# Macaron block on eight cores: order of the attention weight loads, and the last tile's sums in PSUM with its store in parts

## The diff under test

Two things. The order of the weight loads on GpSimd's queue goes from qk0, v0, qk1, qk2, v1, qk3 to qk0, qk1, v0, qk2, qk3, v1. And for the last f2 tile the sum with "s" is made on TensorE: each part of the row gets its own product and the shared one into the same bank (eight matmuls), the first half with 512 columns, the second half as two quarters of 256 columns in two banks. VectorE adds each part once, and the store goes out as a half and two quarters, on the queues of SyncE, ScalarE and SyncE.

```diff
+            def last_tile(kind, t):
+                wait_turned(kind, t)
+                lhs = lnf[:, RING_AT[kind, t] % RING]
+                for what, (w, at), c0, c1 in (("r", (ws, 4), 0, 512), ("i", (wd, 0), 0, 256),
+                                              ("s", (wd, 0), 256, 512)):
+                    d = (kind, t, what)
+                    empty_bank(d)
+                    for i in range(4):
+                        te.matmul(bank(d)[:, 0:c1 - c0], lhs[:, at + i, :], w[:, i, c0:c1],
+                                  start=i == 0, stop=False)
+                    if what == "r":
+                        te.wait_ge(s_xp, XP_AT[kind, t])
+                    for i in range(4):
+                        mm = te.matmul(bank(d)[:, 0:c1 - c0], lhs[:, 8 + i, :], wr[:, i, c0:c1],
+                                       start=False, stop=i == 3)
+                    mm.then_inc(s_piece, 1)
...
             sc.wait_ge(s_last, 2)
-            sc.dma_start(out=y_out[1920:2048, 512:1024], in_=xs(15)[:, 512:1024]).then_inc(s_y[15], 16)
+            sc.dma_start(out=y_out[1920:2048, 512:768], in_=xs(15)[:, 512:768]).then_inc(s_y[15], 16)
...
-                else:
-                    for h in range(2):
-                        v.tensor_tensor(x2[:, h], bank(d), x2[:, h], ADD).then_inc(s_last, 1)
+            def add_last(kind, t):
+                v.wait_ge(s_b3, t + 1)
+                for what, c0, c1 in (("r", 0, 512), ("i", 512, 768), ("s", 768, 1024)):
+                    v.wait_ge(s_piece, PIECE_AT[kind, t, what] + 1)
+                    v.tensor_tensor(xs(t)[:, c0:c1], bank((kind, t, what))[:, 0:c1 - c0],
+                                    xs(t)[:, c0:c1], ADD).then_inc(s_last, 1)
...
             add_bias("n1", 0)
+            load_qk(1)
+            shift_scale("n1", 2)
             load_v(0)
-            shift_scale("n1", 2)
-            load_qk(1)
             add_bias("n1", 1)
...
             load_qk(2)
             shift_scale("n2", 2)
+            load_qk(3)
             load_v(1)
-            load_qk(3)
...
             sync.wait_ge(s_last, 1)
             sync.dma_start(out=y_out[1920:2048, 0:512], in_=xs(15)[:, 0:512]).then_inc(s_y[15], 16)
+            sync.wait_ge(s_last, 3)
+            sync.dma_start(out=y_out[1920:2048, 768:1024],
+                           in_=xs(15)[:, 768:1024]).then_inc(s_y[15], 16)
```

More of the change, by code:

```diff
@@ L84 @@
             ADDED["w", _d[1]] = _ad
+    elif _d[:2] == ("f2", NT - 1):
+        pass
     elif _d[2] == "r":
@@ L371, in ffn_piece @@
                 mm.then_inc(s_piece, 1)
+            def last_tile(kind, t):
[14 more added lines that the diff above has]
+                    mm.then_inc(s_piece, 1)
             def ffn_tile(kind, t):
+                if (kind, t) == ("f2", NT - 1):
+                    last_tile(kind, t)
+                    return
                 wait_turned(kind, t)
@@ L848, in add_both @@
                     mean_of("n2", t)
-                elif t < NT - 1:
+                else:
                     v.tensor_tensor(x2, both, x2, ADD).then_inc(s_add, 1)
-                else:
-                    for h in range(2):
-                        v.tensor_tensor(x2[:, h], bank(d), x2[:, h], ADD).then_inc(s_last, 1)
+            def add_last(kind, t):
[4 more added lines that the diff above has]
+                                    xs(t)[:, c0:c1], ADD).then_inc(s_last, 1)
             def add_out(t):
@@ L997, in _ @@
                 for kind, t in FFN_D[b]:
+                    if (kind, t) == ("f2", NT - 1):
+                        add_last(kind, t)
+                        continue
                     add_parts(kind, t)
@@ L1210, in _ @@
             sync.dma_start(out=y_out[1920:2048, 0:512], in_=xs(15)[:, 0:512]).then_inc(s_y[15], 16)
+            sync.wait_ge(s_last, 3)
+            sync.dma_start(out=y_out[1920:2048, 768:1024],
+                           in_=xs(15)[:, 768:1024]).then_inc(s_y[15], 16)
             for t in range(NT):
-                sync.wait_ge(s_y[t], 16 if t < NT - 1 else 32)
+                sync.wait_ge(s_y[t], 16 if t < NT - 1 else 48)
     return nc
```

## What the kernel has to compute

```python
# x: (8, 2048, 1024) fp32; ffn is a complex linear layer on the halves of a row
def ffn(x):                      # W_real, W_imag: 512x512, unfolded from tensor-train factors
    xr, xi = split(x, 2, axis=-1)
    return concat([xr @ W_real.T - xi @ W_imag.T + b_r,
                   xr @ W_imag.T + xi @ W_real.T + b_i], axis=-1)
x = x + 0.5 * ffn(layernorm(x))
x = x + attn(layernorm(x))       # 16 heads of 64; causal softmax in chunks of 64 tokens,
                                 # plus a sigmoid gate on prefix sums of chunk means; then W_out
x = x + 0.5 * ffn(layernorm(x))
```

## The kernel as it stood

| what | value |
|---|---|
| median of 3 runs | 368.04 us (367.5 to 370.93) |
| time of the profiled execution | 366.9 us |
| its span, slowest core (all cores) | 365.4 us (364.5 to 365.4) |
| granted TensorE clock of the cores | 0.988 to 1.0 |
| TensorE matmul busy | 341.3 us, 93% |
| VectorE, ScalarE, GpSimd busy | 246.3 (67%), 190.0 (52%), 204.2 us (56%) |
| chain that ended last | TensorE 77%, DMA 10%, VectorE 5% |

### Profiler output for the unedited kernel

The page is one execution under the profiler, slowest core; times in us unless marked ns, Lnnn a source line. Parts: engine busy times, 40 slices in busy tenths (PEclk is TensorE's granted clock), DMA queues, the critical chain, the costliest instruction groups (busy, mean ns, idle before and its releaser), DMA issues.

```text
span 365.4 us, 8506 instructions; the slowest of 8 cores (364.5 to 365.4 us)
## 1 busy us (share of the span) xinstructions
PE 341.3 (93%) x2749; PEld 163.4 (45%) x2792; DVE 246.3 (67%) x437; ACT 190.0 (52%) x371; POOL 204.2 (56%) x158
## 2 busy tenths in 40 slices
PE   4597899899999999999999999999999999999995
PEld 3454644344443444444444444445444444445442
DVE  3986587478777664578759675488456564685886
ACT  1885355445671476748700456758802667544450
POOL 3796169828188269766362065954480565930293
PEclk9999999999999999999999999999999999999999
DMA  6999999999444034432494022225344131324147
GB/s 175 285 200 162 147 145 167 171 148 222 150 79 96 2 73 109 111 58 59 118 225 150 0 45 57 60 44 90 60 114 172 31 57 32 74 44 174 31 80 294
DMA packets 79371, 41.23 MB, mean 113 GB/s; under 512 B 60384, under 2 KB 74976, under 8 KB 79328
## 3 DMA queue, kind: packets, MB, share of 16 engines
q1 hardware_dynamic: 63680, 28.72, 35.2%
q0 software_dynamic: 15504, 11.70, 21.9%
q10 hardware_dynamic: 144, 0.26, 0.2%
HBM read 26.16 MB, written 8.39 MB: 95 GB/s over the span
## 4 chain that ended last, share of the span: by engine, by line
PE 77%; DMA 10%; DVE 5%; issue 3%; POOL 3%; ACT 1%; DVEq 0%; SPq 0%; POOLq 0%; ACTq 0%
PE D L370 20%; PE D L392 15%; PE D L422 13%; PE D L411 13%; PE D L403 12%; DMA wqk<-w_qk 8%; POOL x_sb L1029 2%; DMA x_sb<-x_in 2%; DVE x_sb L832 1%; POOL stage L1024 1%; PE SS L443 1%; PE PVt L443 1%; DVE x_sb L850 1%; DVE ws L890 1%; PE PVt L465 1%
## 5 line engine op out<-in xcount | busy, mean ns | idle before, releaser
L1029 POOL TENSOR_TENSOR x_sb<-x_sb,bias_sb 128x1024 f32<-128x1024 f32 x32 | 75.2, 2352 | 21.1 <-ACT stage L672 17.6
L1024 POOL TENSOR_SCALAR stage<-x_sb,negm,rstd 128x1024 bf16<-128x1024 f32 x40 | 47.6, 1192 | 55.3 <-ACT rstd L651 55.1
L1044 POOL TENSOR_TENSOR P<-P,smr 128x512 bf16<-128x512 bf16 x32 | 33.3, 1042 | 67.7 <-DVE smr L921 67.7
L422 PE MATMUL D<-wv,ln2t 128*128 128x512 bf16 x251 | 59.4, 379 | 0.4 <-issue 0.2
L403 PE MATMUL D<-ln2t,wqk 128*128 128x512 bf16 x230 | 55.7, 379 | 1.9 <-DMA wqk<-w_qk 1.1
L411 PE MATMUL D<-ln2t,wqk 128*128 128x512 bf16 x232 | 55.2, 380 | 1.3 <-issue 1.3
L392 PE MATMUL D<-wo,qT 128*128 128x512 bf16 x248 | 54.8, 379 | 1.5 <-issue 0.7
L736 ACT CAST qT<-D 128x512 bf16<-128x512 f32 x32 | 18.5, 577 | 54.7 <-PE D L403 50.0
L392 PEld LDWEIGHTS D<-wo,qT 128*128 128x128 bf16 x256 | 24.8, 98 | 30.0 <-issue 0.5
L422 PEld LDWEIGHTS D<-wv,ln2t 128*128 128x128 bf16 x256 | 24.7, 98 | 29.4
L743 ACT CAST kT<-D 128x512 bf16<-128x512 f32 x32 | 18.7, 585 | 35.7 <-PE D L411 34.5
(11 more groups left out here) (121 smaller groups left out, 467.6 us busy)
## 6 DMA issues: line engine op xcount, KB each, us to landing
y_out<-x_sb SPq DMA_DIRECT2D x15, 512.0 KB, 3.1
x_sb<-x_in SPq DMA_DIRECT2D x10, 512.0 KB, 10.6
wqk<-w_qk POOLq DMA_DIRECT2D x4, 1024.0 KB, 23.1
x_sb<-x_in POOLq DMA_DIRECT2D x6, 512.0 KB, 5.9
wv<-w_v POOLq DMA_DIRECT2D x2, 1024.0 KB, 20.9
wo<-w_out POOLq DMA_DIRECT2D x4, 512.0 KB, 21.4
bias_sb<-bias_in SPq DMA_DIRECT2D x1, 512.0 KB, 9.0
PT<-P SPq DMA_TRANSPOSE x32, 2.5
```

The costliest lines, as they stand in the source:

```text
L422: mm = te.matmul(bank(d), ln2t[:, i, i4 * 128:i4 * 128 + 128], wv[:, i, half * 512:half * 512 + 512], start=i == 0, stop=i == 7)
L1024: g.tensor_scalar(stage[:, k % 3, :], xs(t), negm[:, m:m + 1], rstd[:, m:m + 1], ADD, MULT).then_inc(s_n[which], 1)
L1029: g.tensor_tensor(xs(t), xs(t), bias_sb[:], ADD).then_inc(s_b1 if which == "n1" else s_b3, 1)
L1044: g.tensor_tensor(p3, p3, smr[:, u % 2].unsqueeze(2).broadcast_to((128, 8, 64)), MULT).then_inc(s_pn, 1)
```

## Forecast, written ahead of the run

TensorE was taken to bound the kernel, 93% busy and 77% of the chain that ended last. Loads 1.1 us plus tail 0.6 us made 1.7 us, from 368.0 to about 366.2 us, range 364.7 to 368.0.

## On the chip

New time over old: 1.0353, so slower.

| | before | changed |
|---|---|---|
| median | 367.81 us (367.5 to 370.93) | 382.77 us |
| ratio, 95% interval | | 1.0353 (1.0244 to 1.0462) |
| spans of the profiled execution, cores 0 to 7 | 364.9, 365.0, 365.2, 364.7, 365.4, 364.5, 364.9, 365.2 | 372.7, 374.2, 367.3, 374.4, 374.8, 372.5, 378.8, 378.5 |
| granted clock of the cores, profiled execution | 0.988 to 1.0 | 0.973 to 0.990 |

The kernel became about 13 us slower (0.0353 of 367.8). Ratios leave disturbed runs out (the others of the changed kernel took 379.0 to 383.97 us), so a median need not match its ratio exactly.

What follows compares the result with a forecast made beforehand.

Steps and rivals of the forecast that it cites:

- 1.1 us saved at a wait for weights: At query piece f = 6, 66.87 us: TensorE's 1.11 us wait for the last wqk piece goes, nearly all lasting.
- the tail: Last f2 tile: TensorE ends near 361.9 us, last store goes out near 362.4, half as large; gain 0.5 to 0.8 us.
- The adverse case: wv, last in the queue, lands past its use at about 69.6 us; added tail matmuls cost 0.86 us: 369.5 us.
- wv was forecast to land near 66.8 us: Second half of wv, exchanged with the last wqk piece: lands near 66.8 us, ahead of first use at about 70.7 us.
- The exchange of the first half of wv with the second wqk piece: Early weight loads, v0 and qk1 exchanged: should do nothing, since neither was waited for.

## Review

### Why the prediction was wrong

It forecast 366.2 us (364.7 to 368.0), 1.1 us saved at a wait for weights and 0.6 us in the tail (368.0 less 1.7 is 366.3, a slip of no weight). The kernel took 3.5% more.

**The main cause.** In the new order of wv's second half and the last wqk piece the DMA transposes of the first block came late and ran into loads of x (input tiles 8 to 11) on GpSimd's queue, and beside these the rest of them took 15 to 20 us (before, about half as many took 5 to 7 us). The second half of wv, which moves in packets of 1024 bytes, now ran beside the transposes, where a wqk piece with packets of 512 bytes had run. The two queues moved packets one for one (1561 of weights and 1564 of transposes in 10 us on the slowest core, 0.94 to 1.00 over the eight), and the transposes fell to 1213 to 1578 packets a core from 55 to 65 us, where it had been 2021 to 2261. On seven of the cores 6090 to 6543 of 8192 were through, instead of about 7130, when loads of x with packets of 4096 bytes began; beside those the last of the rest began at 102.0 to 106.5 us on those seven cores (before: 93.6 at the latest), and TensorE on the slowest core waited 6.8 and 3.9 us for PT, the transposed softmax.

With those two weight loads exchanged back and all else of the change kept, the ratio to the kernel before was 1.0015 (0.998 to 1.0049). With the new order kept and the x loads held until the transposes had landed it was 1.0003 (0.9971 to 1.0034). With only the x loads issued earlier in the kernel before, it was 1.0266 (1.0227 to 1.0305). So it is shown that the order of these two loads costs the time, and that it costs it through the collision with the x loads. How the order makes the transposes late is shown only in part (see what stays open).

**The step that failed: the loads taken as a matter between the queue and their users.** The prediction asked when each weight lands and when it is used, said of the 1.1 us that "nearly all should last", and put no price on what else runs on the 16 DMA engines. The page of before showed these 90% busy or more in each slice from 9 to 91 us, and the softmax transposes run on another queue of the same engines:

```profile
DMA  6999999999444034432494022225344131324147
```

The adverse case that it named (wv past its use, 369.5 us) was again one of landing and use. What the runs showed in its place is the delay of the transposes, from about 2159 to 1474 packets in 10 us (means of the cores), and the 8 to 14 us by which the seven cores ended later where the late transposes met the x loads.

**Second failed step: the saved wait taken as pure gain.** Without the wait for wqk the softmax loop ran ahead, and with it GpSimd's issue of the first x load: 80.69 to 82.69 us on the seven cores that lost most, 82.73 to 83.84 us before. The packets of x, behind the weights on the same queue, began no sooner for that (85.2 to 87.6 us on these cores, 84.7 to 87.0 before), but they did not fall back with the transposes either. On the eighth core, where TensorE waited 1.97 us for wv, the first x load was issued at 84.80 us and its packets began at 89.1; 7150 transposes were through, and that core lost 2 us.

**The exchange itself.** The wait for wqk did go. But wv was forecast to land near 66.8 us, ahead of its use, and landed at 69.1 us on the slowest core, which waited 1.34 us for it, where it had waited 0.80 us for wqk before: there the wait only moved. With the x loads held back, seven cores spanned 362.8 to 364.7 us (before: 364.5 to 365.4), which is most of the forecast gain; the eighth waited 1.76 us for wv and ended at 366.9 us, and the slowest core is the metric.

**What held.** The tail: about 0.5 us less from the last tile's first product to the end (middle of the cores, 7.18 to 6.69 us), forecast as 0.5 to 0.8; in the time of the whole kernel, with those two weight loads exchanged back, that gain isn't resolved. The exchange of the first half of wv with the second wqk piece was forecast to do nothing, and with it and the new tail alone the time was that of before. The reason given, that neither was waited for, holds for the core that was read; five others had waited 0.33 to 1.41 us for the second wqk piece at 43 to 44 us. With that exchange none did, but the wait for the last wqk piece was 0.69 to 2.12 us where it had been 0.32 to 1.21.

**The clock as an extra.** In 12 us with 1.32 us of TensorE work the mean granted clock was 0.62, and 0.86 in the next 16 us (0.50 from 99.9 to 113.5 us), and the output products took 16.18 us where they had taken 13.97. So 2.2 us of the loss on that core come behind the wait, not in it.

**What stays open.** With wv's second half in 512-byte packets, the new order kept, the transposes were level with the kernel before at 65 us (2121 and 2113 packets, mean of the cores), yet behind at 85 us (6214 and 6571), and the ratio was 1.0232 (1.0105 to 1.0359). So the packet size of wv is not the whole of it: by the interval at least 1% of the time stayed lost. The x loads can't have made that lag, since their packets began at 85.2 us or later in that run; from 65 to 75 us both queues moved fewer packets than before (1799 against 2024 of the weights), and the reason wasn't found. Larger packets are shown to slow the transposes (with wo, the output weights, in 1024-byte packets they moved 2613 instead of 4458 from 65 to 85 us, and the kernel took 1.0147 of its time before, a longer wait for wqk included), but they are not shown to be all of it here. Nor is it shown why x and transposes together moved only 125 GB/s on core 6 from 90 to 100 us, and x nearly alone, with its loads held back, 203 GB/s.

### What to carry to other kernels

Before you reorder loads, list what shares the DMA engines with each of them and in what packet sizes: beside a queue with packets twice as large, another queue's small packets advanced at 0.59 to 0.68 of their pace (2613 of 4458 and 1474 of 2159 packets, means of the cores), though the weight queue moved about as many bytes as before. Then ask whether what is issued later will still start behind what is due first: here the loads of x began when they had before, and met transposes that were late. Where loads can wait, hold them behind the landing of what is needed first, rather than rely on a gap of a microsecond or two between them: so held, the new order cost nothing (1.0003).

### What was unexpected of the hardware

- In the changed kernel packets of x, beside transposes that were still queued, took longer: 338 to 434 ns on average over a core's 512 of 4096 bytes on the seven cores that lost most, 277 on the eighth, 196 to 249 ns before. (With the x loads issued earlier in the kernel before, it was only 213 to 308 ns, and the last of the transposes still began at 98.1 to 105.7 us.) From 90 to 100 us on core 6 the DMA view reads, after the change:

```profile
DMA packets 1208, 1.25 MB, mean 125 GB/s; under 512 B 956, under 2 KB 956, under 8 KB 1208
...
q0 software_dynamic: 276, 1.03, 78.2%
q1 hardware_dynamic: 932, 0.22, 29.8%
```

  With the x loads held back until the transposes were through, the same stretch of the same core reads:

```profile
DMA packets 604, 2.03 MB, mean 203 GB/s; under 512 B 115, under 2 KB 115, under 8 KB 603
...
q0 software_dynamic: 538, 2.00, 67.6%
```

  The engines read 108% and 68% busy with the two queues together, and moved 125 and 203 GB/s.
- A lag of about a tenth of the transposes went with a large loss: with 6090 to 6543 of 8192 through when x began, instead of some 7130, a core of the changed kernel lost 8 to 14 us. The count alone does not set it: with wo in large packets, three cores with 6120 to 6138 through lost 2.0 to 6.3 us, and with wv in small packets a core with 7117 through lost 5.7 us.
